# Moving the query projections out of the key/value stage into the attention stage, with the core's own rows last, tiles transposed from SBUF, and later jobs and transfers reordered

**Profile.** The page is one execution under the profiler, slowest core; times in us unless marked ns, Lnnn a source line. Parts: engine busy times, 40 slices in busy tenths (PEclk is TensorE's granted clock), DMA queues, the critical chain, the costliest instruction groups (busy, mean ns, idle before and its releaser), DMA issues.

```text
span 1728.0 us, 20618 instructions; the slowest of 8 cores (1705.2 to 1728.0 us)
## 1 busy us (share of the span) xinstructions
PE 1353.1 (78%) x6464; PEld 611.5 (35%) x6464; DVE 1011.6 (59%) x1284; ACT 680.5 (39%) x956; POOL 567.5 (33%) x512
## 2 busy tenths in 40 slices
PE   0495999999999975435540999999999999406999
PEld 0242444444444431111110444444444445302444
DVE  4304779998888402234465999999989455600111
ACT  2271777777676644313311353352442422100000
POOL 2035233344333374734452343333333111300000
PEclk9997999999999996766775999999999999857999
DMA  9999667889988486996559165445625211397992
GB/s 310 222 229 243 191 181 189 189 189 206 232 212 204 129 275 218 235 184 176 171 146 271 49 151 138 131 123 156 147 92 142 79 43 68 83 152 131 180 192 85
DMA packets 296827, 291.35 MB, mean 169 GB/s; under 512 B 232448, under 2 KB 232464, under 8 KB 296720
## 3 DMA queue, kind: packets, MB, share of 16 engines
q1 hardware_dynamic: 250560, 133.75, 36.9%
q0 software_dynamic: 34640, 120.63, 23.5%
q10 hardware_dynamic: 11520, 35.66, 6.9%
HBM read 146.30 MB, written 89.65 MB: 137 GB/s over the span
## 4 chain that ended last, share of the span: by engine, by line
PE 60%; SPq 10%; DMA 8%; POOL 6%; issue 5%; DVE 5%; ACT 4%; ACTq 3%; DVEq 0%; POOLq 0%
PE ps L1126 19%; PE ps L1235 16%; PE ps L1281 9%; PE ps L1264 6%; PE ps L1253 5%; SPq L494 3%; PE ps L1138 3%; SPq L590 3%; SPq L449 2%; POOL out L1066 2%; DMA val<-proj_wT 2%; SPq L527 1%; PE ps L1148 1%; SPq L485 1%; ACT L810 1%
## 5 line engine op out<-in xcount | busy, mean ns | idle before, releaser
L1126 PE MATMUL ps<-w,xT 128*128 128x512 bf16 x2048 | 466.4, 385 | 101.6 <-DMA xT<-xn1d 76.0
L1057 POOL TENSOR_TENSOR out<-val,scl 128x1024 bf16<-128x1024 f32 x126 | 253.4, 2011 | 682.7 <-DVE val L892 682.5
L1235 PE MATMUL ps<-rg,xqT 128*128 128x512 bf16 (+1 forms) x1536 | 315.0, 365 | 63.9 <-DVE val L992 56.1
L1126 PEld LDWEIGHTS ps<-w,xT 128*128 128x128 bf16 x2048 | 199.6, 99 | 337.4 <-issue 117.9
L1235 PEld LDWEIGHTS ps<-rg,xqT 128*128 128x128 bf16 x1536 | 149.7, 99 | 222.4 <-issue 75.2
L889 DVE SCALAR_TENSOR_TENSOR val<-mag,val 128x1024 f32<-128x1024 f32 x126 | 154.2, 1224 | 109.1 <-ACT mag L673 109.1
L1281 PE MATMUL ps<-wd,hqT 128*128 128x512 bf16 x704 | 153.7, 381 | 76.2 <-DMA hqT<-hqd 76.1
L874 DVE TENSOR_REDUCE scl<-val 128x64 f32<-128x1024 f32 x126 | 153.2, 1216 | 61.3 <-DMA val<-w_gate 42.6
L673 ACT ACTIVATE mag<-val 128x1024 f32<-128x1024 f32 x126 | 131.6, 1050 | 141.1 <-DVE val L882 141.0
L892 DVE SCALAR_TENSOR_TENSOR val<-mag,val 128x1024 f32<-128x1024 f32 x126 | 166.7, 1323 | 13.1
L882 DVE TENSOR_TENSOR val<-val,inv 128x1024 f32<-128x1024 f32 x126 | 159.2, 1264 | 13.1
(11 more groups left out here) (86 smaller groups left out, 1215.6 us busy)
## 6 DMA issues: line engine op xcount, KB each, us to landing
xb<-x_all SPq DMA_DIRECT2D x64, 512.0 KB, 10.9
xn1d<-xn SPq DMA_DIRECT2D x64, 256.0 KB, 3.1
val<-conv_wT POOLq DMA_DIRECT2D x32, 512.0 KB, 6.9
val<-w_gate POOLq DMA_DIRECT2D x22, 512.0 KB, 6.7
val<-w_up POOLq DMA_DIRECT2D x22, 512.0 KB, 6.8
hqd<-out POOLq DMA_DIRECT2D x44, 256.0 KB, 2.7
val<-w_down POOLq DMA_DIRECT2D x22, 512.0 KB, 4.7
val<-x_all POOLq DMA_DIRECT2D x16, 512.0 KB, 8.5
```

Of the source, the lines that this page charges most:

```text
L1057: engine.tensor_tensor(blk(out[sl][:]), blk(val[sl][:]), scl[sl][:].unsqueeze(2).broadcast_to([128, 64, QB]), ALU.mult).then_inc(G_out, 1)
L1126: mm = engine.matmul(bank[:], xt[kc][:, i * 128:(i + 1) * 128], wq_[part, kc][:, hh * 512:(hh + 1) * 512], start=kc == 0, stop=kc == 7)
L1235: mm = engine.matmul(bank[:, 0:w], xqT[kc][:, t * 128:(t + 1) * 128], ring[occ % 2][m][kc][:, 0:w], start=kc == 0, stop=kc == 7)
```

**Timings so far.**

| | us |
|---|---|
| time, median of 3 runs (lowest to highest) | 1744.58 (1732.29 to 1820.24) |
| profiled execution, its own time | 1729.58 |
| span of the profiled core | 1728.0 |
| PE busy (matmul) | 1353.1 (78%) |
| DVE busy | 1011.6 (59%) |
| ACT busy | 680.5 (39%) |
| POOL busy | 567.5 (33%) |
| bytes moved by DMA | 291.35 MB |
| largest queue, SyncE's (133.75 MB) | 36.9% of 16 DMA engines |
| mean granted TensorE clock, core 1 | 0.912 |

**Computes.**

```python
xn = layernorm(x)                                # x: (2, 8192, 1024)
# branch 1, linear attention and MLP
a = rmsnorm(xn, scale1)
q, k, v = split(a @ qkv_w.T)                     # 16 heads of 64
q, k = exp(-0.5 * q * q), exp(-0.5 * k * k)
kv = einsum('bhnd,bhne->bhde', k, v)             # sum over all rows of the batch
z = 1.0 / (einsum('bhnd,bhd->bhn', q, k.sum(2)) + 1e-6)
x1 = xn + gamma * (einsum('bhnd,bhde,bhn->bhne', q, kv, z) @ proj_w.T + proj_b)
hdd = gelu(rmsnorm(x1, scale2) @ conv1_w.T + conv1_b)     # hidden 2048
attn = x1 + gamma * (hdd @ conv2_w.T + conv2_b)
# branch 2, feed-forward in simulated FP4: every operand goes through
# fp4_quant_dequant in blocks of 16 (block maximum, scale, round, scale back)
h = silu(fq(xn) @ fq(w_gate).T) * (fq(xn) @ fq(w_up).T)   # 2816 wide
ffn = fq(h) @ fq(w_down).T
return x + attn + ffn
```

**Patch.**

- The core's own 2048 rows come last in the batch (`OG0` 12 instead of 4). Their four transposed groups stay in SBUF, so the 32 query projections run after the `kv` beats: two banks of them in `fin`, group 1 in eight new `qn` beats, groups 2 and 3 in the first eight `proj` beats. The attention output overwrites the query features in place (`phb`).
- Normalised tiles no longer go to DRAM: each 128 x 1024 tile is transposed by one DMA from SBUF to SBUF. Statistics are made for pairs of tiles at fixed beats.
- `make_plan`: the `w`, `p`, `1`, `2` folds are spread between the `g` and `u` jobs, and the `x` jobs run in the last third of the `kv` beats; two credits (VectorE and GpSimd) pace them. The six `idle` beats are gone.
- The loads of `xqT` and `ring 0` are issued during `qn` and the first `proj` beats; `c1` and `c2` are loaded by the SyncE queue; the `d_oa` traffic of the MLP goes to GpSimd's queue.
- The last five MLP beats stand after the last unit. The down weights are loaded in half pieces (512 output columns each), 20 of 44 of them and 20 of the first 22 hidden pieces during the last four units.

```diff
-OG0 = 4
+OG0 = 12
...
     beats += [('fin', 0)]
+    beats += [('qn', j) for j in range(8)]
     beats += [('proj', t) for t in range(T_own)]
-    beats += [('idle', i) for i in range(6)]
...
-    beats += units[:8]
-    for n, c in enumerate(convs):
-        beats += [c, units[8 + n]]
-    beats += units[8 + len(convs):]
+    beats += units[:6]
+    rest, tail, done = units[6:], 5, 0
+    for k, u in enumerate(rest):
+        beats.append(u)
+        upto = (k + 1) * (len(convs) - tail) // len(rest)
+        beats += convs[done:upto]
+        done = upto
+    beats += convs[done:]
...
+    xjobs = [('x', t) for t in range(T_own)]
+    dve = {'g': 6.0, 'u': 6.0, 'd': 6.0, 'x': 7.2}
+    pool = {'g': 3.2, 'u': 3.2, 'd': 3.2, 'x': 3.2, 'p': 3.6, '2': 3.6, 'w': 0.6, '1': 1.2}
...
         if kind == 'kv':
-            own = OG0 <= a // 4 < OG0 + NGO
-            cred += (10.8 if own else 7.3) - (7.2 if a % 4 == 0 else 0.0)
+            cd += 7.3 - 3.0 * stat.count(b)
+            cp += 7.3
...
+            q = xjobs if xjobs and kind == 'kv' and b >= T_all - T_own - 4 + xjobs[0][1] else jobs
...
-        def xn_store(g, i):
-            engine.dma_start(d_xn1[g * 512 + i * 128:g * 512 + i * 128 + 128, :], xn1[i][:]
...
-            for kc in range(8):
-                engine.dma_start(xT[g % 2][kc][:],
-                                 d_xn1[g * 512:(g + 1) * 512, kc * 128:(kc + 1) * 128],
-                                 transpose=True).then_inc(L_xT[g % 2], 16)
+        def xT_load(n):
+            sp.wait_ge(A_norm, n + 1)
+            if n >= 16:
+                sp.wait_ge(P_v, 2 * (n - 16) + 2)
+            elif n >= 8:
+                sp.wait_ge(V_wv, 8)
+            engine.dma_start(xT[(n // 4) % 4][:, :, (n % 4) * 128:(n % 4 + 1) * 128],
+                             xn1[n % 4][:], transpose=True).then_inc(L_xn[n % 4], 16)
...
+            elif kind == 'qn':
+                xqT_load(a)
             elif kind == 'proj':
...
-                if a == 3:
-                    xqT_load()
-                if a == 7:
-                    ring_load(0)
+                if a < 4:
+                    ring_load(0, (2 * a, 2 * a + 1))
+                if a == 6:
+                    x2T_load(0)
+                if a >= 8:
+                    ring_load(1, (a - 8,))
...
+                elif a == (5, 0):
+                    sp.wait_ge(P_up, pair0[5, 0])
+                    wd_load(0, 16)
+                elif occ == 5:
+                    sp.wait_ge(P_up, pair0[a])
+                    hqT_load(0, 8 * u - 8, min(8 * u, 20))
+                    if u == 3:
+                        wd_load(16, 20)
...
             elif kind == 'drain' and a == 0:
                 sp.wait_ge(P_up, n_pairs)
-                for kc in range(22):
-                    engine.dma_start(wd[kc][:], d_wdqT[:, kc * 128:(kc + 1) * 128],
-                                     transpose=True).then_inc(L_wd, 16)
-                hqT_load(0, 0, 22)
+                wd_load(20, 44)
+                sp.wait_ge(P_c1, 16 * NGO)
+                hqT_load(0, 20, 22)
                 hqT_load(1, 0, 22)
...
         for b, (kind, a) in enumerate(beats):
             if kind == 'kv':
...
                 project(B[0], t, 1, 0, P_k)
                 project(B[1], t, 1, 1, P_k)
-                if own(t):
-                    query(g, 2 * i)
...
                 project(B[3], t, 2, 1, P_v)
-                if own(t):
-                    query(g, 2 * i + 1)
             elif kind == 'fin':
+                query(0, 0)
+                query(0, 1)
                 kv(T_all - 1)
-                for j in range(8):
-                    num_den(0, j)
+                for j in range(2, 8):
+                    query(0, j)
+            elif kind == 'qn':
+                query(1, a)
+                num_den(0, a)
             elif kind == 'proj':
...
                 if g + 1 < NGO:
                     num_den(g + 1, 2 * i)
                     num_den(g + 1, 2 * i + 1)
+                for hh in range(2):
+                    if g + 2 < NGO:
+                        query(g + 2, 2 * i + hh)
+                    proj_half(a, hh)
```

More of the change, by code:

```diff
@@ L69, in make_plan @@
+    beats += convs[done:]
     beats += [('drain', 0), ('drain', 1)]
     beats += [('down', t) for t in range(T_own)]
-    jobs = [('w', kc) for kc in range(8)] + [('p', r) for r in range(8)]
+    jobs = []
+    folds = [('w', kc) for kc in range(8)] + [('p', r) for r in range(8)]
+    for m in range(16):
+        folds += [('1', m), ('2', m)]
     for r in range(IFF // 128):
[L74 to L79, removed]
+        for k in 'gu':
+            jobs += [(k, r)] + folds[:1 + r % 2]
+            del folds[:1 + r % 2]
@@ L80, in make_plan @@
+    jobs += folds
     jobs += [('d', r) for r in range(IFF // 128)]
-    cost = {'w': 1.0, 'p': 1.0, '1': 0.5, '2': 0.5, 'x': 7.7, 'g': 6.9, 'u': 6.9,
-            'd': 6.9}
+    xjobs = [('x', t) for t in range(T_own)]
+    dve = {'g': 6.0, 'u': 6.0, 'd': 6.0, 'x': 7.2}
+    pool = {'g': 3.2, 'u': 3.2, 'd': 3.2, 'x': 3.2, 'p': 3.6, '2': 3.6, 'w': 0.6, '1': 1.2}
+    stat = [stat_beat(p) for p in range(T_all // 2)]
     items = []
-    nj = 0
-    cred = 0.0
+    cd = cp = 0.0
     for b, (kind, a) in enumerate(beats):
@@ new lines, in make_plan @@
+            cp += 7.3
+        elif kind == 'fin':
+            cd += 8.0
+            cp += 12.0
+        elif kind == 'qn':
+            cd += 1.5
+            cp += 2.0
+        elif kind == 'proj':
+            cd += 3.8 if a < T_own // 2 else 0.5
+            cp += 2.4 if a < T_own // 2 else 0.0
+        elif kind == 'unit':
+            cd -= 0.4
+            cp += 4.2
+            items.append(Item('h', a, b))
+        elif kind == 'conv1':
+            cd += 6.9
+            cp += 6.9
+        elif kind == 'conv2':
+            cd += 5.4
+            cp += 5.0
@@ new lines, in make_plan @@
+        room = 3
+        while room:
+            q = xjobs if xjobs and kind == 'kv' and b >= T_all - T_own - 4 + xjobs[0][1] else jobs
+            if not q and xjobs:
+                q = xjobs
+            if kind not in ('kv', 'unit') and xjobs:
+                q = xjobs
+            if not q or kind == 'unit':
+                break
+            k = q[0][0]
+            if cd < dve.get(k, 0.0) or cp < pool[k]:
+                break
+            cd -= dve.get(k, 0.0)
+            cp -= pool[k]
+            items.append(Item(k, q[0][1], b))
+            q.pop(0)
@@ L103, in make_plan @@
             room -= 1
-        cred = min(cred, 10.0)
-    assert nj == len(jobs), (nj, len(jobs))
+        cd = min(cd, 10.0)
+        cp = min(cp, 10.0)
+    assert not jobs and not xjobs, (jobs, xjobs)
     return beats, items
@@ L207, in build_nc @@
     L_v = sems('l_wv', 8)
-    L_x = [sems(f'l_x{s}_', 4) for s in range(2)]
-    L_xn = sems('l_xn1', 4)
-    L_xT = sems('l_xT', 2)
+    L_x = sems('l_x', 6)
+    L_xn = sems('l_xn1_', 4)
     L_const = sems('l_const', 5)
@@ L321, in build_nc @@
     ssq = lin('ssq', [128, T_own], F32)
[L322 to L325, removed]
+    bnb = [lin(f'bnb{i}', [128, 24], F32) for i in range(2)]
+    mv = lin('mv', [128, 2 * T_all], F32)
+    lnb = [lin(f'lnb{i}', [128, 4], F32) for i in range(2)]
+    rall = lin('rall', [128, T_all], F32)
+    nall = lin('nall', [128, 16], F32)
     kvbd = lin('kvbd', [128, 1024], BF16)
@@ L335, in build_nc @@
     inv = [at(f'inv{i}', [128, 64], F32, SLOT0 + i * SLOTB + 8448) for i in range(NSLOT)]
[L337 to L343, removed]
+    xqT = [at(f'xqT{kc}', [128, S_core], BF16, A0 + kc * 4 * KB) for kc in range(8)]
+    xT = [at(f'xT{s}', [128, 8, 512], BF16, A0 + (32 + 8 * s) * KB) for s in range(4)]
@@ L344, in build_nc @@
     wq_ = {}
-    for part in range(3):
+    for part, o in ((0, 64), (1, 80), (2, 96)):
         for kc in range(8):
[L347 to L355, removed]
@@ L383, in build_nc @@
[L383 to L394, removed]
@@ L395, in build_nc @@
[L395 to L402, removed]
+            wq_[part, kc] = at(f'w{part}_{kc}', [128, C], BF16, A0 + (o + 2 * kc) * KB)
@@ new lines, in build_nc @@
+    stA = [at(f'stA{i}', [128, C], F32, A0 + i * 4 * KB) for i in range(8)]
+    stB = [at(f'stB{i}', [128, C], F32, A0 + (48 + i * 4) * KB) for i in range(8)]
+    xb = [at(f'xb{i}', [128, C], F32, A0 + (112 + 4 * i) * KB) for i in range(6)]
+    xn1 = [at(f'xn1_{i}', [128, C], BF16, A0 + (136 + 2 * i) * KB) for i in range(4)]
+    ksq = [at(f'ksq{i}', [128, C], F32, A0 + (144 + 4 * i) * KB) for i in range(2)]
+    kphi = [at(f'kphi{i}', [128, C], BF16, A0 + (152 + 2 * i) * KB) for i in range(2)]
@@ new lines, in build_nc @@
+    vext = [at(f'vext{i}', [128, NH * 65], BF16, A0 + 156 * KB + 2080 * i) for i in range(2)]
+    rowt = at('rowt', [1, C], F32, SLOT0 + 3 * SLOTB)
+    phb = [[at(f'phb{g}_{j}', [128, 512], BF16,
+               A0 + ((128 if g == 0 else 24 + 8 * g) + j) * KB) for j in range(8)]
+           for g in range(NGO)]
```

(115 more changed lines are left out.)

536 lines of the change are left out of this document (257 added, 279 removed).

**After the run.** Run time went up by 1.4%.

The changed kernel takes 1765.46 us (median of 4 runs, 1755.86 to 1804.5) beside 1740.04 us for the kernel before on the same chips. The ratio is 1.0137, with a 95% interval of 1.0086 to 1.0188: about 1.4% slower. Now and then an execution takes some per cent longer, with one die's cores at a lower granted clock (here 1804.5 us, and 1820.24 us of the kernel before); ratios and comparisons leave such executions out. The profiled execution took 1770.37 us, with a span of 1768.6 us (core 5).

What follows compares the result with a forecast made beforehand. The prediction took TensorE to bound most of the key/value stage and the units, but to be starved between them; savings of 35 + 10 + 110 + 60 = 215 from 1729.58 gave about 1515 us, range 1455 to 1600.

Steps and rivals of the forecast that it cites:

- Start, -10 us: Start of the kernel: the first wait for transposed tiles (65.1 us) loses about 10 us by skipping DRAM.
- Attention stretch and the stall in the units, -110 us: Last value projection to 946 us: some 310 us should need about 200, limited by ScalarE and short two-bank chains; saves 110.
- Tail, -60 us: Before the down stage: five MLP beats and early transfers cover about 60 of the 76 us TensorE stands still.
- Units stay bound by TensorE: Units, the long run from 946 us: they stay TensorE-bound; no saving of their own in the sum.
- Key/value stage, -35 us: Key/value stage: 55 us off as 32 query projections leave, 20 given back because VectorE has under 14% to spare.
- The strongest way to the other side: One-piece SBUF transposes starve TensorE: 4 us more on 64 tiles costs 256 us, ending near 1770; chance of slower 0.04.

**Why the prediction was wrong.**

The prediction was 1515 us, faster by 12%; measured were 1765.46 us, slower by 1.4%. It was a sum of savings in the stages; what it said of four of them came out about right, and of the fifth, the key/value stage, wrong.

- **Start, -10 us:** right. The first wait for a transposed tile fell from 65.1 to 53.3 us.
- **Attention stretch and the stall in the units, -110 us:** right. From the end of the key/value stage to the first unit the time fell from 241.3 to 179.1 us, and the units, without their wait of 50.5 us for VectorE, by 41.4: 103.6 us together. The first of these figures is not independent of the term that failed: all 48 scaling jobs had been worked off in the lengthened key/value stage. When 32 of them were moved into the attention stretch it took 275.0 us.
- **Tail, -60 us:** right. The gap before the down stage fell from 76.0 to 6.1 us, while the last MLP pieces now run and the weights and hidden rows are loaded.
- **Units stay bound by TensorE:** right; it was busy 546 of 569 us.
- **Key/value stage, -35 us (55 off for the query projections, 20 back for VectorE):** wrong. It grew from 577.2 to 801.6 us, by 224.4, though 55 us of query projections had left it. This term alone turns the outcome: 35 + 224 is 259 us, and 1515 + 259 is 1774.

The step that failed was to price the key/value stage by busy time alone: 55 us less for TensorE, 20 back because VectorE had under 14% to spare, and nothing for waiting. The change also spread the scaling jobs (`w`, `p`, `1`, `2`, which multiply a weight tile by a factor) between the quantisation jobs (`g`, `u`, which take a weight tile through VectorE, ScalarE and GpSimd), and the prediction put no price on that. They are little work; what they took was lookahead. All jobs share four slots; the load of a tile is asked for when the job four places earlier is finished. In the kernel before, the quantisation jobs of this stage follow one another, so the three tiles behind the one just finished have already been asked for, and a load of some 6 us hides. With one or two scaling jobs behind each quantisation job, the next weight tile is asked for only when the tile two before it has gone through VectorE and GpSimd; and VectorE rounds that tile only after it has scaled the one between, which must have landed. So the load stands inside the loop: load, scaling, rounding of the tile before, its product, a scaling job, next load. One round took 15.4 and 18.5 us where the trace was followed, and beats 8 to 40 took 13.5 to 18.5 us each (means of eight), where the kernel before takes 7.4 to 7.5 in beats 32 to 56, and the changed kernel 7.4 to 8.0 in its last 24 beats, in which no scaling job stands. In the chain that ended last, the loads of gate and up weights are 32% of the time from 200 to 650 us, and TensorE has no part. Since VectorE's program sets one order and makes the statistics of coming tiles between the jobs, ScalarE (219.6 us) and through it TensorE (233.3 us) waited with it.

That this is the main cause, and not only a reading, rests on four measurements. With the scaling jobs taken out from between the quantisation jobs of that stage and nothing else of the change undone, the stage took 558 us instead of 802, and the kernel 1611.72 us, 0.9315 of the kernel before, although the same scaling jobs lengthened the attention stretch by 96 us. With them in two blocks, of which one met the quantisation jobs of the core's own rows, it took 1650.97 us, 0.9542 of the kernel before, with beats of 7.8 us where the blocks were away and 17.2 us where one met those jobs. With the interleaved order left as it is, but rounding put before scaling and the absolute value it needs at the start of ScalarE's beat, the loop was opened at another place: VectorE's waits for gate and up weights fell from 303.7 to 76.2 us, the stage took 619 us, and the kernel 1609.55 us. And the kernel before, with scaling jobs put between its first 24 quantisation jobs, grew by 53 us in this stage and took 1763.3 us instead of 1717.48 to 1729.85. The last two times are of one execution each.

The loop does not carry the whole miss. No run came into the forecast range of 1455 to 1600 us (the fastest execution took 1602.01): where the stage was down to 558 us, near the 542 that the forecast implies, the attention stretch had grown, and where that stretch stayed at 178 us, the stage took 619.

The strongest way to the other side that I had named was that the one-piece transposes from SBUF starve TensorE at 4 us a tile. The time would have come out right by it, about 1770 us, and for the wrong reason: TensorE waited for such a tile only once, for the first one. A rival that I formed after the result, that the statistics had lost a beat of slack against ScalarE, explains little: with that beat given back the kernel took 1728.3 us, the stage 773 instead of 802, and TensorE was still busy for only 151.6 of the 300 us from 200 to 500. A fixed slack puts off the moment at which the engines wait for a slow loop; it doesn't make the loop faster.

The granted TensorE clock fell with the waiting: it was 0.75 to 0.77 from 200 to 650 us, against 1.00 in the kernel before from 200 to 500. Behind an idle time of 6.61 us the 32 key and value matmuls of a beat took 9.12 us, at a granted clock of 0.80 (300.68 to 312.80 us); in the next beat, behind 2.24 us, they took 7.07 us at 1.00. In the slower of the two beats a weight load came every 0.43 us up to 305.34 us and every 0.21 us after it: the lower and then the higher of the two levels, 1.2 and 2.4 GHz. The Trainium skill says in "TensorE: Matmul & The Clock Gate", Part 1: "the default state is throttled, and activity releases the throttle". The trace agrees with that, by these two beats. TensorE's busy time rose by 39.6 us in all (1353.1 to 1392.7) for the same matmuls. This is a consequence of the waiting (with the scaling jobs moved away the clock was 0.99 again), and a cost only where TensorE is waited for; in the chain from 200 to 650 us it is not. What it costs elsewhere is not shown.

What is not settled is how much of the 224 us each of the scaling jobs' parts in the loop (GpSimd's product of 2.37 us, the store, ScalarE's share in `w` and `1`) accounts for; the runs vary the order, not the parts. Nor is it shown whether the 1515 us could be reached at all.

**What to carry to other kernels.**

When jobs share a ring of buffers and a static order, count how many jobs of the slow kind are loaded ahead of the one in work, and not only the work: cheap jobs between them take slots and cut that number. Then walk the loop once around, from the request of a load through every engine that works off its instructions in one order to the next request, and compare it with the beat. If no engine is busy and the DMA engines are not full either, look for such a loop in the waits, and for an engine that waits for an input before it finishes work that would free a buffer.

**What the runs showed of the hardware.**

- Transposing a 128 x 1024 bf16 tile from SBUF to SBUF in one DMA took 4.6 us in the median from issue to landing (3.1 to 23.5, changed kernel). At 7.4 to 8.0 us a beat it kept up, with no wait of TensorE put down to it behind the first tile.
- The mean granted TensorE clock over the whole kernel was 0.91 before the change (0.906 to 0.912 by core), 0.92 after it (0.914 to 0.922) and 0.95 with the scaling jobs separated (0.947 to 0.951). That it hardly moved with the change hides two stages that moved against each other: 1.00 to about 0.76 from 200 to 500 us, and 0.96 to 0.99 in the units.
